# Mixture-of-experts dispatch on one core: GpSimd waits for the landing at every third scatter of one stretch

## What was changed

It acts on the rows of the last 15 tiles (from tile 49 on), and the results of slots 1 to 7: before a scatter whose number within its chunk (for rows) or in all (for results) is a multiple of three, GpSimd waits until the scatter before it has landed.

```diff
+GROUP = 3
+GROUPED = 8
@@ send_rows(q)
             for k in range(2):
+                at = q % CT * 2 + k
+                if q >= TILES - SCATTER_LAG and at % GROUP == 0:
+                    landed(c, at)
                 beside_products()
                 pool.indirect_dma_start(
                     tokens_to, bass.IndirectOffsetOnAxis(ap=place[:, k, q:q + 1], axis=0),
                     rows[:, c % RING, q % CT, k, :], None).then_inc(sent[c % RING], 16)
+
+        def landed(c, count):
+            if count == 0:
+                pool.wait_ge(sent[(c - 1) % RING], rows_sent(c - 1))
+            else:
+                pool.wait_ge(sent[c % RING], rows_sent(c - RING) + 16 * count)
@@ return_results(n)
             for r in range(row_parts(n)):
+                if 1 <= n < GROUPED and (n * NR + r) % GROUP == 0:
+                    if r == 0:
+                        pool.wait_ge(returned[(n - 1) % YRING], rows_returned(n - 1))
+                    else:
+                        pool.wait_ge(returned[v], 16 * r)
                 beside_products()
```

## What the kernel has to compute

```python
x = x + tanh(g_xattn[0]) * L0_xattn(layernorm(x), ctx, ctx, mask, ...)
x = x + tanh(g_ffn[0])   * L0_ffn(layernorm(x), router_w, w_fc, b_fc, w_proj, b_proj)
x = x + tanh(g_xattn[1]) * L1_xattn(layernorm(x), ctx, ctx, mask, ...)
x = x + tanh(g_ffn[1])   * L1_ffn(layernorm(x), W1, b1, W2, b2)     # quantized

def L0_ffn(x, ...):          # N = 8192 tokens, C = 128, E = 8 experts, H = 512
    probs = softmax(xf @ router_w.T)
    topk_probs, topk_idx = top_k(probs, 2)
    topk_probs = topk_probs / sum(topk_probs, axis=-1)
    combine = zeros((N, E)).at[arange(N)[:, None], topk_idx].add(topk_probs)
    h = gelu_new(einsum('nc,ech->neh', xf, w_fc) + b_fc)
    out = einsum('neh,ehc->nec', h, w_proj) + b_proj
    return einsum('nec,ne->nc', out, combine)
```

## Where the time went without the edit

| | before |
|---|---|
| median of three runs | 906.9 us |
| profiled execution | 898.27 us |
| its span | 896.5 us |
| granted TensorE clock, mean | 0.891 |
| TensorE busy | 711.5 us (79%) |
| VectorE busy | 702.9 us (78%) |
| ScalarE busy | 571.0 us (64%) |
| GpSimd busy | 587.2 us (66%) |
| scatters of token rows, line 554 | 128, from 107.4 to 429.7 us |
| scatters of results, line 573 | 142, from 402.7 to 674.0 us |

### Profiler output for the unedited kernel

How to read it: one execution, slowest core, us unless ns; L and a number is a source line. 1 busy time by engine, 2 the same in 40 slices (tenths; PEclk the granted TensorE clock), 3 DMA queues, 4 the chain that set the end, 5 groups by cost and what they waited for, 6 DMA issues and landing times. The chain is left out here.

```text
span 896.5 us, 19681 instructions
## 1 busy us (share of the span) xinstructions
PE 711.5 (79%) x6547; PEld 554.2 (62%) x6550; DVE 702.9 (78%) x1835; ACT 571.0 (64%) x1176; POOL 587.2 (66%) x565
## 2 busy tenths in 40 slices
PE   5998889999999998697098988899973788456535
PEld 3776667777777777576077777778852567323134
DVE  4899988888988989486176766777754799889987
ACT  4666666766776664564166665767763888488755
POOL 4675588888877787756655664565665995188810
PEclk9999999999999989899589999999985999875568
DMA  9414631323333124656177777778836933000005
GB/s 242 130 38 141 106 131 62 134 94 103 109 96 121 54 85 143 232 167 200 56 225 258 238 249 226 230 238 259 271 103 234 303 107 107 15 1 0 1 28 162
DMA packets 95428, 127.69 MB, mean 142 GB/s; under 512 B 20528, under 2 KB 65152, under 8 KB 94304
## 3 DMA queue, kind: packets, MB, share of 16 engines
q1 hardware_dynamic: 85760, 108.00, 39.3%
q0 software_dynamic: 8672, 17.99, 5.8%
q10 hardware_dynamic: 896, 0.43, 0.2%
HBM read 82.76 MB, written 43.53 MB: 141 GB/s over the span
## 5 line engine op out<-in xcount | busy, mean ns | idle before, releaser
L573 POOL DMA_INDIRECT m_results<-a_probs,e_to x142 | 150.0, 1057 | 99.9 <-ACT a_probs L806 49.9
L784 ACT ACTIVATE room<-a_ps_s,e_bias 128x512 f32<-128x512 f32 (+1 forms) x160 | 102.2, 651 | 98.9 <-PE a_ps_s L1090 46.7
L582 POOL TENSOR_TENSOR a_probs<-a_probs,a_top 128x1024 f32<-128x1024 f32 x64 | 122.0, 1907 | 59.6 <-DVE a_top L1644 58.1
L554 POOL DMA_INDIRECT m_tokens_to<-r_rows,r_place x128 | 132.9, 1038 | 34.3 <-issue 32.0
L1664 DVE CAST e_hp<-room 128x512 fp32r<-128x512 f32 (+1 forms) x160 | 66.8, 417 | 84.0 <-remote 28.2
L701 ACT ACTIVATE a_probs_t<-a_ps_pt 128x512 f32<-128x512 f32 x128 | 69.8, 592 | 85.1 <-PE a_ps_pt L990 84.4
L1666 DVE TENSOR_TENSOR e_hp<-room,e_hp 128x512 fp32r<-128x512 f32 (+1 forms) x160 | 102.4, 640 | 5.5
L1596 DVE TENSOR_TENSOR a_probs<-a_ps_s,a_mask 128x1024 f32<-128x1024 f32 x64 | 77.9, 1218 | 14.6 <-PE a_ps_s L871 8.1
L974 PEld LDWEIGHTS a_ps_o<-a_vals,a_probs_t 128*64 128x64 f32 x2048 | 69.4, 140 | 30.6 <-issue 29.7
L974 PE MATMUL a_ps_o<-a_vals,a_probs_t 128*64 128x18 f32 x2048 | 77.4, 214 | 8.5 <-issue 6.9
L1644 DVE TENSOR_REDUCE a_top<-a_probs 128x16 f32<-128x1024 f32 x64 | 77.2, 1207 | 0.1
(11 more groups left out here) (396 smaller groups left out, 1909.4 us busy)
## 6 DMA issues: line engine op xcount, KB each, us to landing
e_weights<-m_weights_to SPq DMA_DIRECT2D x80, 512.0 KB
m_weights_to<-r_parts SPq DMA_DIRECT2D x8, 1024.0 KB
room<-m_tokens_to SPq DMA_DIRECT2D x31, 264.0 KB
c_two<-m_results SPq DMA_DIRECT2D x3, 1536.0 KB, 11.5
a_ctx_in<-in_ctx_dram SPq DMA_DIRECT2D x17, 256.0 KB, 3.2
m_keys_t<-n_keys SPq DMA_DIRECT2D x16, 256.0 KB
m_values<-n_values SPq DMA_DIRECT2D x16, 256.0 KB
out_dram<-x_all SPq DMA_DIRECT2D x15, 256.0 KB, 2.3
```

The costliest lines, as they stand in the source:

```text
L554: pool.indirect_dma_start(tokens_to, bass.IndirectOffsetOnAxis(ap=place[:, k, q:q + 1], axis=0), rows[:, c % RING, q % CT, k, :], None).th ...
L573: pool.indirect_dma_start(results, bass.IndirectOffsetOnAxis(ap=to[:, v, r:r + 1], axis=0), y[:, v, r], None).then_inc(returned[v], 16)
L582: pool.tensor_tensor(probs[:, j], probs[:, j], top[:, j].unsqueeze(2).broadcast_to([P, HEADS, SEQ]), ALU.subtract).then_inc(shifted, 1)
L784: act.activation(h[:, c, at], ps_h[c][:, at], ACT.Gelu_apprx_tanh, bias=bias[:, n % ROWS, c:c + 1]).then_inc(h_sb, 1)
```

## On the chip

Slower: a run takes 2.6% more time than it did.

| | before | after |
|---|---|---|
| median | 906.96 us (10 runs, 903.52 to 912.5) | 931.18 us (10 runs, 924.52 to 934.62) |
| ratio | | 1.0263, 95% interval 1.0231 to 1.0295: slower |
| profiled execution, span | 898.27, 896.5 us | 930.29, 928.6 us |
| TensorE busy | 711.5 us | 717.3 us |
| GpSimd busy | 587.2 us | 584.7 us |

The engines do the same work in both; 32 us of waiting have come in between the profiled executions, 24 us between the medians. The profiled execution of the kernel before, 898.27 us, is shorter than all ten of its timed runs, so distances between the two profiles are some us too large. In the rounds of the first four experiments three of seven executions of the kernel before (908.36, 909.59 and 912.34 us) count as slow and are left out, and its time there is 897.7 us, the median of the other four.

What follows compares the result with a forecast made beforehand. It took neither arithmetic nor DMA but GpSimd's unbroken scatters as the bound from 422 to 449 us, TensorE for the experts after. 22 us plus 3 gained, less 6 for buffers, left 19: 906.9 - 19 = 888 us, range 876 to 909.

Steps and rivals of the forecast that it cites:

- the stall comes from the unbroken train: From 422 to 449 us, GpSimd's scatters without a pause were claimed to cause the other engines' 27 us stall.
- 4 to 12 us for each handshake: While scatters run unbroken, 422 to 449 us, each handshake between the other engines was claimed to take this long.
- 22 us back of the stall: Of the 27 us stall from 422 to 449 us, 22 us were expected back.
- 3 us more by a faster clock behind it: The 6 us after the stall, run at granted clock 0.50, would run at full clock: 3 us gained.
- 15 waits of 2 to 3 us: Waits added on the 44 scatters, guessed to put GpSimd 30 to 45 us later through its list, partly covered.
- some 6 us in which slots 9 to 15 wait for a buffer: Results' eight buffers: slots 9 to 15 wait for an earlier slot's return, a loss of some 6 us.
- 8 us for a slot's return against 7.4 us for its computation: A slot's four scatters take 5.1 us and one or two waits, about 8 us; slots are otherwise gated every 7.4.
- the experts after it are bound by TensorE, so the gain should reach the end: After the changed stretch TensorE was claimed to set the pace, so the 19 us gain would last to the end.
- The rival: Stall not from the unbroken train, or three in a row hold others up as long: about 917 us; slower chance 0.13.

Runs made afterwards that it cites:

- the first four experiments: Changed kernel with waits on token rows alone (916.26 us), results alone (912.42), more waits in slots 8 to 19 (932.95), or none on tiles 49 to 55 (932.15).
- breaks to slot 19: The changed kernel plus a landing wait at every sixth scatter in slots 8 to 19; 932.95 us against 897.7, ratio 1.0381.

## Afterwards

### Why the prediction was wrong

The prediction was 888 us, from 906.9, with a range of 876 to 909; the change took 931.18 us, a ratio of 1.0263.

**The main cause.** The landing waits put GpSimd 41 us behind its times in the kernel before, and the backlog cost more than the broken train gave. On the last token rows and the results of slots 1 to 7, 14 of the waits lengthen GpSimd's list by 42 us (the distance between the scatter before and the one after each wait, less the 1.26 us of an unbroken pair), and slot 8's first result leaves at 520.2 instead of 479.1 us. First the results' eight buffers ran out: a lead of 26 us at slot 8 shrank to 1 us at slot 16. Then, the waits being over at 517 us, the backlog went out as 36 scatters without a pause, and under them TensorE stood idle for 20.0 and 12.5 us: slot 17 was 31 us late, and so was slot 39. From 571 us on GpSimd waited for ScalarE again, 44.7 us in all, and its last scatter, which the next stage waits for, started at 705.9 instead of 674.0 us.

Each half of the change loses time alone: with the waits on the token rows alone the kernel took 1.0214 of the time before (1.0131 to 1.0296), with TensorE idle for 35.3 us under a train of 41 scatters; with those on the results alone 1.0163 (1.0095 to 1.023), with 20.0 us idle under a train of 18 and 11.5 and 10.5 us under a later one of 26. The halves don't add up to the whole, 1.0263.

With further waits at every sixth scatter in all later slots, so that no train was longer than six, TensorE's stall was gone and slot 39 was ready at 673 instead of 700 us, but the time was 931.28 us (before on that chip: 903.49). There the 18 further waits lengthened GpSimd's list by 49 us, and the list itself ended the stage: its last scatter started at 710.3 us. What the changed kernel would take without its second stall and without such a price no run shows.

**Right: the stall comes from the unbroken train.** The forecast read the 27 us in which TensorE, VectorE, ScalarE and the DMA engines stood nearly still as the work of GpSimd's scatters without a pause. After the change TensorE is busy for all of that stretch. In every kernel in which 18 or more scatters went without a pause, TensorE stood idle for 20 us or more in all, at the time of that train or up to 9 us after it: 410 to 443 us before, and 414 to 437, 453 to 506, 496 to 529, 515 to 561, 517 to 564 and 591 to 626 us in the others. Cutting the train at 517 us moved the stall from 531 to 600 us. The forecast's 4 to 12 us for each handshake mix two lengths: single waits of VectorE and ScalarE there lasted 7.8 to 12.4 us, and such a wait holds more than one handover. In the kernel before VectorE started 4.4 and 5.7 us after ScalarE had evicted its input (427.1 to 431.4 and 439.8 to 445.4 us), and ScalarE 6.5 us after VectorE (432.6 to 439.1 us); right after the train VectorE followed ScalarE within 0.1 us (448.2 us).

**Right: the gain at first.** Forecast were 22 us back of the stall and 3 us more by a faster clock behind it. Slot 8 was gated 26 us earlier (452 instead of 478 us), in spite of 10 us lost at slot 2. Of these 10 us five went with GpSimd's five waits on the rows of tiles 49 to 55: without them slot 2 was gated at 409 instead of 414 us. Most of the rest seems to be no effect of the change, since the kernel with waits on the results alone, still the same program there as before, gated it at 408 us. No cost of those five waits is seen at the end: without them the kernel took 932.15 us.

**Right in size, its effect missed: the waits.** Forecast were 15 waits of 2 to 3 us, 30 to 45 us in all; the first was already met when GpSimd came to it, and the other 14 cost 42 us, 3.0 us each on average. The Trainium skill, DMA: Bandwidth & Descriptors, section "Anatomy of one DMA — SWDGE (gpsimd) path", gives about 2.0 us for a DMA from GpSimd plus its bytes over 436e3, most of it the receipt of the last write. Worked out from that figure, my estimate for the 67,584 bytes of a scatter (128 rows of 528 bytes) is 2.2 us. The trace agrees at the low end only: from a scatter's start to the next one's, over a landing wait, it has 2.50 us twice and 3.6 to 5.7 us in the other twelve.

**Wrong: "some 6 us in which slots 9 to 15 wait for a buffer".** The lead of 26 us at slot 8 was down to 1 us at slot 16: 25 us, where the forecast's sum has 6. The forecast set 8 us for a slot's return against 7.4 us for its computation. But 7.4 us was read from a stretch after the stall; with the train broken the slots came every 6.4 us (slots 4 to 8, 427 to 452 us), a slot's return took 8.9 us (seven slots from 458.0 to 520.2 us), and slot 1's results couldn't leave before 458 us, 27 us later than before. From 450 to 520 us VectorE and ScalarE waited 32.8 and 29.4 us for returned buffers.

**Wrong, and the step that turned the sign: "the experts after it are bound by TensorE, so the gain should reach the end".** That holds for a GpSimd that keeps up. This one was 41 us behind, so its pacing waits for slots 8 to 16 were met before it came to them and 36 scatters went without a pause from 517 to 564 us; by the forecast's own theory that had to stall the rest, and it did, 20.0 and 12.5 us. The sum has nothing for it. From slot 17 to slot 39 the experts stayed 27 to 31 us late. The forecast used GpSimd's delay only against the buffers and never asked how the backlog would leave.

**The rival** had the landings only delaying the returns, about 917 us, with no sum behind the figure. The delay was the right thing to fear, but neither of its conditions was met: the stall does come from the unbroken train, and three in a row don't hold the others up as long.

What an unbroken train holds up isn't settled. Shown is that it goes with trains, that the waits it lengthens are handshakes between other engines, and that short ones don't do it; by what path it does wasn't tried. Nor was a pause shorter than a landing.

### What to carry to other kernels

A wait that breaks up a harmful burst is paid by the engine that issues the burst. Before adding it, follow that engine's own list to its last item, not only to the next buffer: ask how a backlog will leave, and whether the next stage starts from the last item, since then enough waits move the end even where they free every other engine. And a pacing rule that works by waiting for a slower partner stops to pace as soon as the paced engine falls behind; the backlog then leaves as one burst, later. With waits half as often, on every sixth scatter, but to the end of the list, the last slot was ready 18 us sooner between the profiles, the last scatter went 12 us later, and the time stayed: 904.5 against 903.49 us.

### What the runs showed of the hardware

Scatters of 128 rows, issued every 1.26 us without a pause, use little of the DMA engines (share 0.17 at 54 GB/s before) and still bring the core nearly to a stop. TensorE's first idle time of over 4 us begins 6 to 13 scatters into the long trains, and single waits of VectorE and ScalarE for each other's handover last up to 15 us: longest waits for a remote event 12.4 us before, 12.1 us with breaks to slot 19, and 15.1 us with waits on the token rows alone, where this stretch (476 to 513 us) shows:

```profile
DVE e_hp L1675 <- remote: 41.0, 3, 15.1
...
PE a_ps_pt L1129 <- ACT room L809: 35.3, 1, 35.3
ACT room L795 <- issue: 29.9, 2, 16.2
```

Trains of six with 1.5 to 5 us between them let TensorE work 40.8 to 44.2 of each 50 us from 500 to 600 us, and a train of ten (375 to 390 us before) left it busy for all of 380 to 390 us. The train itself isn't slowed: most of GpSimd's scatters keep their 0.96 us, and their distance of 1.26 us, while the others stand.

The stall costs the clock as well. The granted clock is at 0.50 in the window from 476 to 512 us of that kernel, where TensorE was busy for 1 of 36 us, and at 1.00 from 422 to 449 us, where it was busy throughout: the lower and the upper of its two levels (1.2 and 2.4 GHz).
